# Normalisation further ahead, a reordered step-size chain, and two products moved from GpSimd to ScalarE in a fused state-space and mixture-of-experts layer

## The chip, the cores and the metric

The kernel runs on one core of a Trainium2 chip. The metric is the device time of one execution in microseconds; the median of three runs is used. The engines are TensorE (PE; PEld is its weight load), VectorE (DVE), ScalarE (ACT), GpSimd (POOL) and SyncE (SP), which work through their own instruction queues and wait for each other on semaphores.

## The reference

The layer takes u of shape 8 x 512 x 128, normalises each row, and adds two branches to the input: a state-space attention and a routed feed-forward network. Cut to what is computed:

```python
xn = layernorm(x)                                  # no weights
z, x, Bg, Cg, dd_dt, dd_A, trap, angles = split(xn @ W_in)
a  = minimum(-softplus(dd_A), -1e-4);  dt = softplus(dd_dt + dt_bias);  adt = a * dt
theta = cumsum(angles * dt)                        # over the sequence
K = rope(rmsnorm(Bg) + B_bias, theta);  Q = rope(rmsnorm(Cg) + C_bias, theta)
beta = sigmoid(trap);  g1 = beta * dt;  g2 = (1 - beta) * exp(adt) * dt_prev
# chunks of the sequence, 4 heads of 64:  y = intra-chunk + exp(ell) * Q @ state
#   state <- chunk_decay * state + weighted outer products of x and K
y = (y + D * x) * silu(z);   attn = y @ W_out
logits = xn @ w_router.T;  top-2 experts of 8, softmax over the two
h = gelu(xn @ w_up[e] + b_up[e]);  ffn = sum of gate * (h @ w_down[e] + b_down[e])
out = x + attn + ffn
```

## The kernel before, in words

The 4096 rows are 32 tiles of 128 (T = 32), in 8 batches of four tiles (B = 8, TB = 4; a batch is one sequence of 512). Each engine's program is one Python function that writes its instructions in the order in which they run; all order is by hand, with named semaphores. Nothing is planned by a scheduler.

**Start and projections.** SyncE loads x (256 KB a batch), W_in between the second and third batch of x, then zeroes the DRAM buffer for the routed rows (5 MB). ScalarE's queue loads small weights, all bias rows broadcast over the partitions (`rowp`, 644 KB), W_out and b_up. VectorE takes row statistics (`row_stats`, L700), and `row_scales` makes the reciprocal root in two halves of 16 tiles, with ScalarE's square root (`root`, L485) in its middle. ScalarE normalises (`normalise`, L493). A batch of normalised rows is split into two fp16 parts, the high by VectorE (`high`, L734), the low by GpSimd (`low`, L352); TensorE transposes both (`turn`, L1131), ScalarE and VectorE copy them out (`high_out` L498, `low_out` L738). TensorE then projects a tile with three products each for 316 and 256 columns (`three`, L1120 to L1122); ScalarE copies the first out (`project_out`, L503), VectorE takes statistics of the second (`bc_squares`, L743). ScalarE normalises two batches ahead, a tile behind each copy, and TensorE turns batch i+1 between the second and third tile of batch i.

**Step sizes, angles and routing.** Over all tiles at once, VectorE computes softplus (an exponential on ScalarE and a series, L799 to L844), the B and C scales with a square root (L810 to L818), the routing (L865 to L943), and reduces rotation angles that TensorE has summed (`reduce_turns`, L901). ScalarE rounds the angles (`turns`, L550) and makes sines and cosines (`sine_cosine`, L555 to L559). The routing ends in slot indices (`sidx`, L943). GpSimd scatters the rows with them, one indirect DMA for each tile and choice (`send`, L411): 16 before the recurrence, and 48 spread over its first half.

**Recurrence.** Tiles run in order, batches 0 to 3 before the feed-forward network and 4 to 7 behind it. For a tile VectorE biases and rotates K and Q of the next tile (`add_bias` L982, `rotate` L992 to L998), makes z's gate and the weighted x (L1016 to L1019), the masked scores (L1024), the outputs (L1030 to L1044) and the gating product (L1047). TensorE makes the inter-chunk and state products, z and x, the intra-chunk products, the transposes of K and Q (L1191), scores (L1199) and the output product. ScalarE scales the inter-chunk output with four copies of 64 columns (L612), copies z and x (L584, L585), normalises B and C (L578, L579), copies the transposes out (L589, L590), and makes the decay exponentials (L573). GpSimd makes the state decay (`std`, L392, tiles 1 and 2 of a batch), the skip term D times x (`xc`, L399; `coef` also holds a diagonal term) and the causal mask (L402), then its scatters. In the second half it gathers expert results instead (L420) and adds the input (L433); ScalarE scales gathered rows (`stage_places`, L641) and VectorE combines them (`combine`, L1057).

**Feed-forward network.** Between the halves, 39 blocks of 256 routed rows go through their expert; the change does not touch it.

Of the kernel before, what the change touches and what calls it, by code (L numbers as in the profile page):

```python
# [13 lines left out]
P = 128  # L14
# [28 lines left out]
N_SS, N_DT, N_DECE, N_SMALL = 6, 26, 27, 40  # L43
# [4 lines left out]
def build(nc, x, w_in, cols, rows, w_out, w_up, b_up, w_dn, b_dn, out):  # L48
# [6 lines left out]
    with ExitStack() as ctx:  # L55
# [3 lines left out]
        def sem(name):  # L59
# [38 lines left out]
        kappa = sb("kappa", [P, NH])  # L98

# [91 lines left out]
            "down_mm", "y_lo", "y_copied", "combine1", "combine2", "x_again", "x_added", "sidx_made", "go", "ident_low", "root_table")}  # L191
# [30 lines left out]
        def _(sp):  # L222
# [74 lines left out]
        def _(pool):  # L297
# [87 lines left out]
            def recurrence(first, last, moves):  # L385
                for i in range(first, last):
                    for j in range(TB):
                        n = i * TB + j
                        if j in (1, 2):

                            pool.wait_ge(S["st_made"], i * 3 + j + 1)
                            pl.tensor_tensor(heads(std[:, :]), heads(st[:, (j - 1) % 2, :]), tok(cd[:, bass.ds(i * (TB * NH) + j * NH, NH)], HD), ALU.mult  # L392
                                             ).then_inc(S["st_decayed"], 1)
# [5 lines left out]
                        pl.tensor_tensor(heads(xc[:, j % 2, :]), heads(xs_raw[:, j % 2, :]), tok(coef[:, bass.ds(i * (TB * NH) + j * NH, NH)], HD), ALU.mult  # L399
                                         ).then_inc(S["xc_made"], 1)  # L400
# [69 lines left out]
        def _(act):  # L470
# [7 lines left out]
            act.dma_start(rowp[:, :], rows.partition_broadcast(P)).then_inc(S["rows_in"], 16)  # L478
            act.dma_start(wo[:, :, :], w_out.rearrange("(c p) d -> p c d", p=P)).then_inc(S["wo_in"], 16)
            act.dma_start(bu[:, :], b_up).then_inc(S["bu_in"], 16)  # L480

            def root(half):
                at = slice(half * T // 2, (half + 1) * T // 2)
                act.wait_ge(S["ln_chain"], 12 * half + 6)
                sc.activation(ln_t[:, at], ve[:, at], ACT.Sqrt).then_inc(S["ln_sqrt"], 1)  # L485

            def normalise(i, j):
                if j == 0:
                    act.wait_ge(S["ln_chain"], 12 * (i // (B // 2)) + 12)
                    if i >= 2:  # L490
                        act.wait_ge(S["rows_lo"], i - 1)
# [42 lines left out]
            sc.activation(omega[:, 0:TH].rearrange("p (t h) -> p t h", h=NH), trap, ACT.Exp).then_inc(S["small_act"], 1)  # L534
            act.wait_ge(S["ell_mm"], 1)
# [26 lines left out]
            turns(1)  # L562
            act.wait_ge(S["route"], R_DIFF)
            sc.activation(rt_m2[:, :], rt_m2[:, :], ACT.Exp).then_inc(S["rt_exp"], 1)
            for n in range(B):
# [36 lines left out]
            def recurrence(first, last, moves):  # L602
              for i in range(first, last):
                for j in range(TB):
                    t, nxt = i * TB + j, i * TB + (j + 1)
                    if j:
# [6 lines left out]
                        a.then_inc(S["y_a"], 1)  # L613
                    moves(i, j)
# [71 lines left out]
        def _(dve):  # L686
# [15 lines left out]
            def row_scales(half):  # L702

                at, c = slice(half * T // 2, (half + 1) * T // 2), 12 * half
                dve.wait_ge(S["stats_done"], (half + 1) * T // 2)
# [3 lines left out]
                v.tensor_tensor(m_, me, mo, ALU.add).then_inc(S["ln_chain"], 1)  # L709
                v.tensor_tensor(n_, me, mo, ALU.subtract).then_inc(S["ln_chain"], 1)  # L710
# [620 lines left out]
```

## Time and profile before

| | us |
|---|---|
| median of three runs | 541.22 (540.73 to 542.11) |
| profiled execution | 544.15 |
| its span | 542.3 |
| VectorE busy | 433.0 (80%) |
| TensorE busy | 392.9 (72%) |
| ScalarE busy | 306.8 (57%) |
| GpSimd busy | 280.9 (52%) |

The span runs from the first to the last instruction of one profiled execution; the execution's own time has a little more around it. A row of the timeline gives the start, the time of a merged group of instructions, engine, line of the kernel, operation, tiles and shapes, and in brackets the idle time of the engine before it and what ended it. The pitch of a group is the time from the start of one instruction to that of the next, which is shorter than the time of one, because instructions overlap. Start times are in microseconds from the span's start.

### The profile page before, as it was taken

How to read it: one execution, taken by the hardware profiler on the slowest of the kernel's cores; microseconds unless marked ns; L12 is line 12 of the kernel's file. 1: busy time of each engine (PE TensorE's matmuls, PEld its weight loads, DVE VectorE, ACT ScalarE, POOL GpSimd, SP SyncE). 2: the span in 40 equal slices, each digit the busy share in tenths (PEclk: the TensorE clock that was granted, in tenths of full speed). 3: DMA queues.
4: the chain of work that ended last, by engine and by line, in shares of the span. 5: the costliest groups of instructions: out<-in, count | busy, mean ns of one | idle time of the engine just before them, and what ended most of it. 6: DMA issues, size and time to landing. Idle time of an engine off the chain costs nothing.

```text
span 542.3 us, 10257 instructions
## 1 busy us (share of the span) xinstructions
PE 392.9 (72%) x2968; PEld 327.3 (60%) x2968; DVE 433.0 (80%) x956; ACT 306.8 (57%) x854; POOL 280.9 (52%) x354
## 2 busy tenths in 40 slices
PE   1477438577878888862899999996597676778860
PEld 1345325366767676752778888885486575667760
DVE  3755697855899999966788878885568999998985
ACT  1476415933566666675666666664265656564751
POOL 6144324578668686870122222222677677777724
PEclk9999859856799999995999999999567988996977
DMA  9900005112112222235333334332722212222205
GB/s 264 389 2 1 1 9 190 35 48 77 58 50 69 70 67 70 60 104 147 73 93 80 98 81 94 87 86 76 196 59 65 61 57 62 56 69 55 69 11 155
DMA packets 51301, 46.04 MB, mean 85 GB/s; under 512 B 26560, under 2 KB 39504, under 8 KB 51248
## 3 DMA queue, kind: packets, MB, share of 16 engines
q1 hardware_dynamic: 44512, 30.92, 20.0%
q0 software_dynamic: 6032, 13.52, 8.7%
q10 hardware_dynamic: 704, 0.94, 0.6%
q8 instruction: 27, 0.44, 0.3%
q14 instruction: 26, 0.21, 0.1%
HBM read 23.52 MB, written 16.72 MB: 74 GB/s over the span
## 4 chain that ended last, share of the span: by engine, by line
PE 33%; DVE 31%; issue 9%; ACT 7%; POOL 4%; DMA 2%; ACTq 1%; DVEq 0%; SPq 0%; POOLq 0%
PE bank L1278 5%; PE bank L1199 4%; PE bank L1191 3%; DVE yg L1047 3%; DVE kq L982 3%; DVE hh L1080 3%; POOL rows_by_expert L411 3%; PE bank L1217 2%; PE bank L1279 2%; PE bank L1260 2%; DVE mm L1024 2%; PE bank L1234 2%; PE bank L1262 2%; PE bank L1261 2%; PE bank L1223 2%
## 5 line engine op out<-in xcount | busy, mean ns | idle before, releaser
L420 POOL DMA_INDIRECT hf<-results_by_expert,sidx x64 | 70.1, 1096 | 35.1 <-issue 17.6
L455 POOL DMA_DIRECT2D results_by_expert<-kq x39 | 28.1, 720 | 107.3 <-DVE kq L1087 103.6
L411 POOL DMA_INDIRECT rows_by_expert<-x_all,sidx x64 | 68.0, 1062 | 20.6 <-issue 16.9
L659 ACT ACTIVATE hf<-bank,bu 128x256 f32<-128x256 f32 x156 | 61.5, 474 | 20.2 <-PE bank L1262 13.0
L1278 PE MATMUL bank<-proj,hh 128*128 x312 | 58.1, 273 | 7.1 <-DVE hh L1080 6.5
L982 DVE TENSOR_TENSOR kq<-bcn,rowp 128x512 f32<-128x512 f32 x66 | 49.6, 791 | 10.1 <-ACT bcn L579 5.5
L1080 DVE TENSOR_TENSOR hh<-hf,hh 128x512 f16<-128x512 f32 x78 | 54.0, 692 | 2.7
L1279 PE MATMUL bank<-proj,hh 128*128 x312 | 55.7, 219 | 0.0
L1199 PE MATMUL bank<-kqt 128*128 128x128 f32 x264 | 43.9, 319 | 11.8 <-ACT kqt L589 10.4
L1260 PE MATMUL bank<-rp,x_all 128*128 128x256 f16 x156 | 43.9, 281 | 11.4 <-DMA rp<-rows_by_expert 11.4
L1191 PE MATMUL bank<-ident,kq 128*128 128x128 f32 x264 | 39.6, 299 | 16.3 <-DVE kq L998 16.1
L1078 DVE CAST hh<-hf 128x512 f16<-128x512 f32 x78 | 33.5, 430 | 20.2 <-ACT hf L659 19.2
L1199 PEld LDWEIGHTS bank<-kqt 128*128 128x128 f32 x264 | 39.1, 227 | 16.4 <-ACT kqt L589 13.8
L1191 PEld LDWEIGHTS bank<-ident,kq 128*128 128x128 f32 x264 | 33.0, 158 | 19.3 <-DVE kq L998 19.3
L1261 PE MATMUL bank<-rp,x_all 128*128 128x256 f16 x156 | 43.7, 280 | 0.0
L1262 PE MATMUL bank<-rp,x_all 128*128 128x256 f16 x156 | 43.7, 280 | 0.0
L573 ACT ACTIVATE em<-ee,nell 128x128 f32<-128x128 f32 x132 | 42.3, 398 | 0.0
L1234 PEld LDWEIGHTS bank<-xg,mm 128*128 128x128 f32 x256 | 38.0, 214 | 6.8 <-issue 1.9
L1278 PEld LDWEIGHTS bank<-proj,hh 128*128 128x128 f16 x312 | 30.5, 98 | 16.5 <-issue 13.6
L1223 PE MATMUL bank<-xw,kq 128*128 128x64 f32 x192 | 30.1, 308 | 12.7 <-DVE xw L1018 12.4
L589 ACT COPY kqt<-bank 128x512 f32<-128x512 f32 x33 | 19.4, 586 | 35.2 <-PE bank L1191 35.1
L1120 PE MATMUL bank<-wh,xh 128*128 128x316 f16 (+1 forms) x97 | 33.5, 346 | 7.8 <-ACT xh L498 4.2
(266 smaller groups left out, 1116.9 us busy)
## 6 DMA issues: line engine op xcount, KB each, us to landing
el<-ell_rows SPq DMA_DIRECT2D x36, 256.0 KB, 3.2
rows_by_expert<-cs SPq DMA_DIRECT2D x1, 5120.0 KB, 17.0
results_by_expert<-kq POOLq DMA_DIRECT2D x39, 128.0 KB, 2.5
x_all<-x SPq DMA_DIRECT2D x8, 256.0 KB, 7.8
proj<-x SPq DMA_DIRECT2D x8, 256.0 KB, 4.8
out<-cs SPq DMA_DIRECT2D x8, 256.0 KB, 2.5
rp<-rows_by_expert SPq DMA_TRANSPOSE x78, 2.6
hh<-w_up SPq DMA_DIRECT2D x2, 512.0 KB, 8.5
```

The source lines that it names most:

```text
L411: pool.indirect_dma_start(xg_dram, bass.IndirectOffsetOnAxis(ap=sidx[:, n:n + 1], axis=0), halves[:, t, :, :].rearrange("p q n -> p (q n)" ...
L420: pool.indirect_dma_start(gb[par][:, t, k, :], None, yg_dram, bass.IndirectOffsetOnAxis(ap=sidx[:, 4 * n + 2 * t + k:4 * n + 2 * t + k + 1 ...
L659: g = sc.activation(hf[:, half, c * RB:(c + 1) * RB], up_banks[par][half][:, c * RB:(c + 1) * RB], ACT.Gelu, bias=bu[:, 2 * half + c:][:, ...
L982: s = v.tensor_tensor(k4[:, q], bcn[:, q * P:(q + 1) * P].unsqueeze(1).to_broadcast([P, NH, P]), b4[:, q], ALU.add)
L1080: v.tensor_tensor(l, f, h, ALU.subtract).then_inc(S["h_lo"], 1)
L1191: m = te.transpose(bank[2 + q][:, h * P:(h + 1) * P], kq[:, par, (q * NH + h) * P:(q * NH + h + 1) * P], ident[:, :])
L1199: m = te.matmul(bank[4][:, h * P:(h + 1) * P], kqt[:, 0, h * P:(h + 1) * P], kqt[:, 1, h * P:(h + 1) * P], start=True, stop=True)
L1260: te.matmul(ps, w_hi, xgt[:, r, 0, :], start=True, stop=False)
L1261: te.matmul(ps, w_hi, xgt[:, r, 1, :], start=False, stop=False)
L1262: m = te.matmul(ps, w_lo, xgt[:, r, 0, :], start=False, stop=True)
L1278: te.matmul(ps, h, w[:, bass.ds(e2, 2 * P)], start=(c == 0), stop=False)
L1279: te.matmul(ps[:, 0:P], l, w[:, bass.ds(e2, P)], start=False, stop=False)
```

## The change

- *Loads.* ScalarE's queue loads only the first 256 columns of the bias rows; the rest, W_out and b_up move to SyncE's queue behind x.
- *Row scales* in three groups: tiles 0 to 7, 8 to 15, 16 to 31. The first chain runs behind eight statistics; the statistics of tiles 16 to 31 are taken inside batch 0 of the projections, four behind each tile, and their scales behind that batch.
- *Normalisation* runs ten tiles ahead of the copies (two are made before the first copy); VectorE's high part moves from the end of a batch behind its second tile.
- *Step sizes.* The exponential's input is made first, its table is loaded by a one-element exponential behind the projections, and the square root of the B and C scales comes behind the exponentials. The five steps from that root move behind the third angle reduction. The last `bc_sums` and the bias and W_out preparation move.
- *Angles.* TensorE sums angles of batches 0 and 1 before the routing counts, batch 2 before the shift products; VectorE's reciprocals and trapezoid weights move behind the first two angle reductions; ScalarE's second `turns` moves behind the gate exponential.
- *Recurrence.* State decay and D times x move from GpSimd to ScalarE, as four scaled copies of 64 columns each.

```diff
+LN_GROUPS = (slice(0, 8), slice(8, 16), slice(16, 32))
 # SyncE, behind x
+            sp.dma_start(rowp[:, 2 * P:], rows[2 * P:].partition_broadcast(P)).then_inc(S["rows_in"], 16)
+            sp.dma_start(wo[:, :, :], w_out.rearrange("(c p) d -> p c d", p=P)).then_inc(S["wo_in"], 16)
+            sp.dma_start(bu[:, :], b_up).then_inc(S["bu_in"], 16)
 # GpSimd, recurrence
-                        if j in (1, 2):
-                            pool.wait_ge(S["st_made"], i * 3 + j + 1)
-                            pl.tensor_tensor(heads(std[:, :]), heads(st[:, (j - 1) % 2, :]), tok(cd[...], HD), ALU.mult).then_inc(S["st_decayed"], 1)
                         pool.wait_ge(S["e_exp"], n + 1)
                         pool.wait_ge(el_in[(j + 1) % TB], (i + (1 if j < TB - 1 else 2)) * 16)
-                        pool.wait_ge(S["x_copied"], i * TB + (j + 1) + 1)
-                        pl.tensor_tensor(heads(xc[:, j % 2, :]), heads(xs_raw[:, j % 2, :]), tok(coef[...], HD), ALU.mult).then_inc(S["xc_made"], 1)
 # ScalarE, projections
+            normalise(2, 0)
+            normalise(2, 1)
             for i in range(B):
                 for j in range(TB):
                     project_out(i, j)
-                    if i + 2 < B:
-                        normalise(i + 2, j)
+                    m = i * TB + j + 10
+                    if m < T:
+                        normalise(m // TB, m % TB)
                     if j == 2 and i + 1 < B:
                         high_out(i + 1)
+                if i == 0:
+                    root(2)
+            sc.activation(exp_warm[:, 0:1], ones[:, 0:1], ACT.Exp).then_inc(S["exp_table"], 1)
-            act.wait_ge(S["small"], N_SS)
-            sc.activation(r_t[:, :, :], ss[:, :, :], ACT.Sqrt).then_inc(S["small_act"], 1)
+            act.wait_ge(S["small"], N_Q8)
             sc.activation(e8[:, :, :], q8[:, :, :], ACT.Exp).then_inc(S["small_act"], 1)
...
+            act.wait_ge(S["small"], N_SS)
+            sc.activation(r_t[:, :, :], ss[:, :, :], ACT.Sqrt).then_inc(S["small_act"], 1)
 # ScalarE, recurrence, behind the inter-chunk copies
+                    if j in (1, 2):
+                        act.wait_ge(S["st_made"], i * 3 + j + 1)
+                        for h in range(NH):
+                            c = slice(h * HD, (h + 1) * HD)
+                            a = sc.activation(std[:, c], st[:, (j - 1) % 2, c], ACT.Copy, scale=cd[...])
+                        a.then_inc(S["st_decayed"], 1)
+                    if t >= 2:
+                        act.wait_ge(S["y_b"], t)
+                    act.wait_ge(S["x_copied"], t + 2)
+                    for h in range(NH):
+                        c = slice(h * HD, (h + 1) * HD)
+                        a = sc.activation(xc[:, j % 2, c], xs_raw[:, j % 2, c], ACT.Copy, scale=coef[...])
+                    a.then_inc(S["xc_made"], 1)
 # VectorE, projections
-            row_stats(0, T // 2)
-            row_scales(0)
+            row_stats(0, 2 * TB)
+            both_scales(0)
...
             for i in range(B):
                 for j in range(TB):
                     bc_squares(i, j)
+                    if i == 0:
+                        row_stats(16 + 4 * j, 20 + 4 * j)
+                    if j == 1 and i + 2 < B:
+                        high(i + 2)
                     if j == 2 and i + 1 < B:
                         low_out(i + 1)
-                if i + 2 < B:
-                    high(i + 2)
+                if i == 0:
+                    row_scales(2, 0)
+                    row_scales(2, 1)
 # TensorE, angles
             theta(0)
+            theta(1)
             pe.wait_ge(S["route"], R_CHOSEN)
...
+            theta(2)
-            pe.wait_ge(S["om_shift"], 5)
+            pe.wait_ge(S["om_shift"], 4)
```

## Rows read from the trace of the kernel before

**Rows 1.** The page, busy time by engine.
```profile
PE 392.9 (72%) x2968; PEld 327.3 (60%) x2968; DVE 433.0 (80%) x956; ACT 306.8 (57%) x854; POOL 280.9 (52%) x354
```

**Rows 2.** Table by stage: stretch, length, busy PE, PEld, DVE, ACT, POOL, clock, DMA.
```profile
126.00:236.00 110.00, 91.23 (x659) 80.07 (x660) 102.35 (x225) 68.46 (x218) 80.74 (x86) 0.92 0.21 65
...
126.00:137.00 11.00, 10.62 (x48) 9.98 (x49) 7.80 (x17) 3.97 (x14) 8.52 (x10) 0.50 0.29 83
...
516.50:527.30 10.80, 7.63 (x43) 6.77 (x41) 9.40 (x17) 5.54 (x19) 2.80 (x5) 0.68 0.03 8
```

**Rows 3.** Timeline of the start: start us, us, engine, line, operation, tiles, [idle before].
```profile
4.46 1.64 DVE L700 BATCH_NORM_STATS2 stats<-x_all 128x6 f32<-128x128 f32 x8
...
10.57 1.78 DVE L700 BATCH_NORM_STATS2 stats<-x_all 128x6 f32<-128x128 f32 x8 [4.48 <-DMA x_all<-x]
...
15.02 1.65 ACT L493 ACTIVATE ee<-x_all,nmr,rstd 128x128 f32<-128x128 f32 x4 [1.37 <-DVE nmr L730]
...
21.09 0.42 PE L1120 MATMUL bank<-wh,xh 128*128 128x316 f16 x1 [1.57 <-DVE xl L738]
```

**Rows 4.** The timeline of the projections, all engines.
```profile
30.78 0.62 PE L1131 MATMUL bank<-ident,x_all 128*128 128x128 f16 x8 [0.77 <-POOL x_all L352]
...
34.46 0.42 ACT L503 COPY proj<-bank 128x316 f32<-128x316 f32 x1 [0.28 <-PE bank L1122]
...
38.03 0.57 ACT L498 COPY xh<-bank 128x512 f16<-128x512 f16 x1
...
38.49 0.43 ACT L503 COPY proj<-bank 128x316 f32<-128x316 f32 x1
...
38.81 0.51 ACT L493 ACTIVATE ee<-x_all,nmr,rstd 128x128 f32<-128x128 f32 x1
...
39.60 0.42 ACT L503 COPY proj<-bank 128x316 f32<-128x316 f32 x1 [0.28 <-PE bank L1122]
...
62.03 0.42 ACT L503 COPY proj<-bank 128x316 f32<-128x316 f32 x1 [0.31 <-PE bank L1122]
```

**Rows 5.** The chain of waits behind the projections: start, us, what.
```profile
64.79 0.33 DVE el L799
...
66.56 1.28 ACT L530
...
68.31 0.30 DVE el L821
...
75.75 0.29 DVE adt L844
```

**Rows 6.** The groups by line: one reduction of the projection stage.
```profile
L748 DVE TENSOR_REDUCE bc<-em 128x4 f32<-128x512 f32 x8 | 5.4, 677 | 0.8 <-POOL em L359 0.8
```

**Rows 7.** The timeline of VectorE from slot indices to first output.
```profile
102.27 0.20 DVE L943 CAST sidx<-slot 128x64 int32<-128x64 f32 x1
...
125.21 0.42 DVE L1030 TENSOR_TENSOR y<-bank,xc 128x256 f32<-128x256 f32 x1 [5.84 <-POOL xc L399]
```

**Rows 8.** Timeline of ScalarE: copies of the transposes, inter-chunk copies.
```profile
189.40 0.59 ACT L589 COPY kqt<-bank 128x512 f32<-128x512 f32 x1 [1.13 <-PE bank L1191]
...
193.03 0.93 ACT L612 ACTIVATE y<-bank,expell 128x64 f32<-128x64 f32 x4 [0.57 <-PE bank L1217]
...
239.56 0.59 ACT L589 COPY kqt<-bank 128x512 f32<-128x512 f32 x1 [1.15 <-PE bank L1191]
...
391.69 0.58 ACT L589 COPY kqt<-bank 128x512 f32<-128x512 f32 x1
...
527.28 0.59 ACT L589 COPY kqt<-bank 128x512 f32<-128x512 f32 x1
```

**Rows 9.** Line L1047 (min/median/max ns), and a burst on VectorE and GpSimd.
```profile
L1047 DVE TENSOR_TENSOR yg<-y,sz x32: 414/426/3116, 125.9 to 527.3; 128x256 f32<-128x256 f32 x32
...
516.50 3.12 DVE L1047 TENSOR_TENSOR yg<-y,sz 128x256 f32<-128x256 f32 x1
...
517.45 0.61 POOL L399 TENSOR_TENSOR xc<-xs_raw,coef 128x256 f32<-128x256 f32 x1
```

More of the change, by code:

```diff
@@ L477, in _, with root @@
             act.dma_start(colp[:, :], cols).then_inc(S["cols_in"], 16)
[L478 to L484, printed above, removed]
+            act.dma_start(rowp[:, 0:2 * P], rows[0:2 * P].partition_broadcast(P)).then_inc(S["nw_in"], 16)
+            def root(g):
+                at = LN_GROUPS[g]
+                act.wait_ge(S["ln_chain"], 12 * g + 6)
                 sc.activation(ln_t[:, at], ve[:, at], ACT.Sqrt).then_inc(S["ln_sqrt"], 1)
@@ L700, in row_stats, with row_scales @@
                     v.bn_stats(stats[:, t * 6:(t + 1) * 6], x_all[:, t * P:(t + 1) * P]).then_inc(S["stats_done"], 1)
-            def row_scales(half):
-                at, c = slice(half * T // 2, (half + 1) * T // 2), 12 * half
-                dve.wait_ge(S["stats_done"], (half + 1) * T // 2)
+            def row_scales(g, part):
+                at, c = LN_GROUPS[g], 12 * g
+                if part == 0:
+                    dve.wait_ge(S["stats_done"], at.stop)
                 sv = stats[:, :].rearrange("p (t s) -> p t s", s=6)
@@ L799, in _ @@
             n = step(v.tensor_tensor(v8[:, :, :], pr[:, :, C_DT:C_DT + 2 * NH], bias8[:, :].unsqueeze(1).to_broadcast([P, T, 2 * NH]), ALU.add))
+            after(n)
+            n = step(v.scalar_tensor_tensor(out=q8[:, :, :], in0=v8[:, :, :], scalar=-1.0, in1=v8[:, :, :], op0=ALU.mult, op1=ALU.min))
+            assert n == N_Q8
+            n = step(v.tensor_scalar(v8[:, :, :], v8[:, :, :], 0.0, None, ALU.max))
             n = step(v.tensor_tensor(squares, bv[:, 1:5:3, :], bv[:, 1:5:3, :], ALU.mult))
-            after(2)
-            n = step(v.scalar_tensor_tensor(out=q8[:, :, :], in0=v8[:, :, :], scalar=-1.0, in1=v8[:, :, :], op0=ALU.mult, op1=ALU.min))
+            after(n)
             n = step(v.scalar_tensor_tensor(out=squares, in0=bv[:, 2:6:3, :], scalar=1.0 / P, in1=squares, op0=ALU.mult, op1=ALU.add))
-            n = step(v.tensor_scalar(v8[:, :, :], v8[:, :, :], 0.0, None, ALU.max))
-            after(4)
+            after(n)
             n = step(v.tensor_scalar(squares, squares, EPS, None, ALU.add))
@@ L908, in _ @@
             rstep(v.tensor_tensor(gate[:, 1, :], gate[:, 0, :], rt_m2[:, :], ALU.mult))
-            reduce_turns(1)
+            dve.wait_ge(S["ell_mm"], 2)
+            dve.wait_ge(S["om_shift"], 5)
+            n = step(v.tensor_tensor(gg[:, 0:TH], bank[4][:, 0:TH], beta[:, 0:TH], ALU.add))
+            after(n)
+            n = step(v.tensor_tensor(gg[:, 0:TH], gg[:, 0:TH], dt_all[:, 0:TH], ALU.mult))
+            n = step(v.tensor_tensor(beta[:, 0:TH], beta[:, 0:TH], dt_all[:, 0:TH], ALU.mult))
             rstep(v.memset(reset[:, :], 1.0))
@@ L916, in _ @@
             rstep(v.tensor_tensor_scan(upto[:, :], reset[:, :], cnt[:, :], 0.0, ALU.mult, ALU.add))
+            reduce_turns(2)
+            dve.wait_ge(S["small_act"], 4)
+            n = step(v.reciprocal(r_bc[:, :, :], r_t[:, :, :]))
+            after(n)
+            n = step(v.tensor_tensor(r_t[:, :, :], r_bc[:, :, :], r_bc[:, :, :], ALU.mult))
+            after(n)
+            n = step(v.tensor_tensor(r_t[:, :, :], r_t[:, :, :], ss[:, :, :], ALU.mult))
+            after(n)
+            n = step(v.tensor_scalar(r_t[:, :, :], r_t[:, :, :], -0.5, 1.5, ALU.mult, ALU.add))
+            after(n)
+            n = step(v.tensor_tensor(r_bc[:, :, :], r_bc[:, :, :], r_t[:, :, :], ALU.mult))
+            after(n)
             ut = upto[:, :].rearrange("p (e t) -> p e t", e=NE)
@@ L1174, in _ @@
             te.matmul(bank[3][:, 0:T * NE], ones[:, :], mm[:, 0:T * NE], start=True, stop=True).then_inc(S["rt_mm"], 1)
[L1175 removed]
+            theta(2)
+            pe.wait_ge(S["om_shift"], 4)
             te.matmul(bank[4][:, 0:TH], shift[:, :], omega[:, 0:TH], start=True, stop=False)
             te.matmul(bank[4][:, 0:TH], wrap[:, :], omega[:, NH:TH + NH], start=False, stop=True).then_inc(S["ell_mm"], 1)
[L1178 removed]
+            for n in range(3, B):
                 theta(n)
```

93 lines of the change are left out of this document (42 added, 51 removed).

## Prediction, written before the change was run

> **What bounds the kernel now.** I read the page's busy shares first: VectorE is the busiest engine at 80% and none is full [rows 1], so the kernel is a row of stages with different limits. The table by stage comes next: in the first recurrence VectorE is busy for 102.35 of 110 us, so there it is the bound [rows 2]. The timeline and the chain of waits tell the other stages, and the reader is to see four things in them.
>
> Start: the statistics of tiles 0 to 7 are done at 6.1 us, but one chain of row scales covers 16 tiles, so VectorE idles 4.48 us for x, ends the next eight at 12.35, the first normalisation starts at 15.02 and the first projection at 21.09 [rows 3].
>
> Projections: a batch of four tiles takes 5.14 us (34.46 to 39.60), although a tile comes out every 0.73 us at the end of the stage (0.42 of copy, 0.31 of wait). The eight transposes of a batch sit in TensorE's queue behind its second tile and wait 0.77 us there: for the batch's last normalisation, VectorE's fp16 copy and GpSimd's difference, one after the other [rows 4].
>
> Step-size chain: from the end of the last projection copy (62.45 [rows 4]) to the first step behind the exponential at 68.31, with a square root and a table load of 1.28 us on the way, and on to 76.04 [rows 5].
>
> Recurrences: the first tile waits 5.84 us for GpSimd's D times x, which is queued behind 16 scatters [rows 7]. Later GpSimd's elementwise instructions hold VectorE up: a gating product whose median is 0.43 takes 3.12 us beside a burst of them [rows 9].
>
> **The change, part by part.** All times are of the profiled execution (span 542.3 us, 544.15 with what lies around it).
>
> *Row scales and normalisation.* Eight tiles are done at 6.1 as now; the chain of scales takes 15.02 - 12.35 = 2.67 us, and I give it the same for a narrower group. So normalisation starts at 8.8 and projection, 6.07 us on as now, at 14.9 [rows 3]. The weights must be there by then; the early queues are lighter, because 0.66 MB (bias rows, W_out, b_up) go behind x on SyncE's queue. They are moved past nothing but the 5 MB of zeros, which come some 2 us later and are wanted only at the scatters: no cost. Before its first copy out ScalarE now waits for the second group's scales: four statistics (0.22 each), the chain (2.67), two normalisations (0.41 each), 4.4 in all from 14.5, when VectorE is through with the first projection's operands, put the first copy at 18.9.
>
> With normalisation two tiles further ahead the transposes find their data. What is left in a batch's ring is two projections (1.46), the transposes (0.62), a third projection (0.73), its copy (0.32: 38.49 to 38.81), a normalisation (0.41), the fp16 copy-out (0.46: 38.03 to 38.49) and 0.15 of handovers: 4.15 us, or 3.75 where no normalisation is left (batches 5, 6) [rows 3, 4]. Batch 0 also carries 16 statistics (3.5 on VectorE) and the third chain of scales, whose root stops ScalarE's copies: I take 6.0, and 4.6 for batch 1. Sum: 18.9 + 6.0 + 4.6 + 3 x 4.15 + 2 x 3.75 + 2.6 for the last batch = 52.0 against 62.45: **-10.4**. Bounds: from batch 2 on the batches keep 5.14 and the end is 57.8 (-4.6); they take TensorE's 3.6 alone, 50 (-12.5).
>
> *Step-size chain.* Behind the last copy come one reduction (0.62 of its 0.68 [rows 6]), the add (0.33 [rows 5]), the min and the exponential on the same 256 columns (0.43 each by that row) and 0.5 of handovers: 2.3 us where it was 5.86 (62.45 to 68.31). **-3.5**. The exponential's table is loaded behind the last copy, beside that VectorE work; without the cover it costs up to its 1.28: bounds -2.2 and -3.8. The two loads around the square root lie beside the 7.4 us of VectorE steps up to 75.75 [rows 5].
>
> *Angles and routing.* VectorE gets the last reduction (0.6) and two short adds earlier, and in the middle the five steps of the B and C scales, which ran beside the table load between 66.56 and 68.31 (1.75 at most) [rows 5]; reciprocals and trapezoid weights move behind the first angle reductions. TensorE's shift products move behind the angle sums of batches 1 and 2; what waits for them, the trapezoid weights, is itself moved later. VectorE's work there is no smaller. In my schedule of the queues the first sine starts a little earlier, the third to fifth angle reductions wait for VectorE, and the slot indices come 26.7 us after 76.04 instead of 26.4 (102.47 [rows 7]): **+0.3**, bounds -2 and +3.
>
> *First recurrence tiles.* The scatters keep GpSimd until 125.21 less D times x (0.61 [rows 9]) and a handover, 124.5. The changed GpSimd has only a mask to make then. ScalarE makes D times x long before, so tile 0's output and tile 1's scores, state and projection run under the scatters, instead of behind them at TensorE's lower level (granted 0.50, 1.2 GHz, from 126 to 137 [rows 2]). Laid out queue by queue, the transposes of tile 3 end 3.3 us nearer to the slot indices: **-3.3**, bounds -1 and -6.
>
> *State decay and D times x on ScalarE.* The nearest row for four 64-wide scaled copies is the four of the inter-chunk term: 0.93 together, a pitch of 0.2, so 0.8 a group [rows 8]. ScalarE gets 0.8 in each tile and 0.8 more in two of four. In the tile at 189.40 the inter-chunk copies begin 3.63 us behind the copy of the transposes [rows 8]. Behind them stand 0.8 of their own, now 0.8 and 0.8, and four copies of z, x, B and C (1.1): the next transposes are copied 7.15 us on, in tiles 1 and 2 of a batch. VectorE's instructions at their undisturbed length add up to 6.4, 6.4, 6.2 and 6.0 in the four kinds of tile (6.8 with stalls, by 102.35 over some 15 tiles [rows 2]). So tiles 1 and 2 become ScalarE's: 7.15 + 7.15 + 6.6 + 6.4, with what masks still disturb, = 27.3 against 28.7 (189.40 to 239.56 is seven tiles, 7.17 each [rows 8]). Over 13 tiles -4.5; I take **-4**, bounds +1 (pitch 0.3, nearer to wider copies) and -6.
>
> In the second recurrence 15 tiles take 9.04 each (391.69 to 527.28 [rows 8]). A tile also has two gate copies on ScalarE (0.6), two combinations on VectorE (0.6), and GpSimd's bursts of add, D times x and mask at 0.6 to 0.7 each. Without D times x and decay a burst of 1.3 stays in tiles 2 and 3 of a batch and a mask in the others: 7.75 + 7.75 + 8.35 + 8.0 = 31.9, or 120 for 15 tiles. To that I add 4 for the cold first tile, as now, and half of some 10 us that tiles at a lower clock cost now (the one behind the 3.12 us product was granted 0.68 and took 10.8 [rows 2, 9]): 129 against 135.6. As the cut in bursts may save more than the masks' share I counted, I take **-8**, bounds 0 (every clock loss stays, pitch 0.3) and -14.
>
> Two rules speak to these terms. [Rows 9] show the product held for longer than several GpSimd instructions together. The Trainium skill, "SBUF — State Buffer", section "Who interferes with whom", says that the loser is blocked for one whole instruction of the other engine; by that the rest of a burst costs 0.65 and not 1.3, and the sum would be 5 us lower. The row decides against it. For the copies [rows 8] show 0.2 a piece. The Trainium skill, "ScalarE: Activation LUTs", section "What ACT_TABLE_LOAD costs", gives 186 + 93 + 0.833 ns a column less 93 of overlap, as an estimate 0.24; by that the sum would be some 5 us higher.
>
> **Sum.** -10.4 - 3.5 + 0.3 - 3.3 - 4 - 8 = -28.9: the profiled execution would take 515.3. The median shown is 541.22, 2.9 under that execution, so I forecast 512.3.
>
> **Rivals.** *ScalarE eats the recurrences' gain*: its inserted copies bind every tile, and both recurrences come out even: 541.2 - 16.9 = 524. For it: it has the longest ring in half of the tiles. Against: the stalls it removes are longer than its copies. *Bursts vanish*: GpSimd, no longer waiting for x, runs its masks where VectorE reads PSUM, and no clock is lost: -14 there, 506. Against: gathers tie it to the end of VectorE's tile. *Slow projections*: new holes between 15 and 26 us leave TensorE at its lower level for the whole stage, 0.7 more a tile: the stage ends near 70, 533 in all. Against: the last tiles' 0.73 is full speed, with waits among them [rows 4]. *Slower*: TensorE waits 0.7 longer for the copied transposes in the 16 ScalarE-bound tiles, and its clock falls as it did behind the 3.12 us product (10.8 instead of 8, some 3 us). All 16: 512.3 + 48 = 560; it decides from ten such tiles on. Against: that hole was 2.7 us long. *The change does not reach the end*, because scatters and gathers fix it: 541. Against: the scatters start with the slot indices and move with them.
>
> **Chances.** Forecast (506 to 518) 0.50; ScalarE 0.20; bursts vanish 0.13; slow projections 0.05; no effect 0.04; slower 0.08. The range 501 to 526 leaves out the last three and edges of the others. Faster by over 0.3% (what a measurement can tell from no change) 0.88, within it 0.04, slower 0.08.
>
> **What would show it.** First normalisation near 8.8, first projection near 14.9, last projection copy near 52 with batches of 4.15; 2.3 us from there to the exponential's use; slot indices 26.7 us behind the chain; no wait of VectorE for D times x in the first tile; copied transposes 7.15 apart in tiles 1 and 2. It is wrong if batches stay at 5, if table loads stand in the chain, or if ScalarE's copies have a pitch of 0.3.

## The result, and the profile after

Ten runs of the changed kernel have a median of 518.61 us (513.35 to 521.98), ten of the kernel before, in the same rounds, 542.37 (538.29 to 547.82). The ratio is 0.956 (95% interval 0.952 to 0.960). The forecast was 512.3 with a range of 501 to 526: direction and range held, and the gain was a fifth smaller than forecast, just outside the band of 506 to 518. The profiled execution went from 544.15 to 520.65 us (span 542.3 to 518.9), 23.4 in span where the sum said 28.9.

The busy shares of the page of the changed kernel; beside [rows 1], 45 us of work has moved onto ScalarE and 35 off GpSimd:

```profile
PE 383.7 (74%) x2968; PEld 321.1 (62%) x2968; DVE 416.4 (80%) x968; ACT 351.9 (68%) x1051; POOL 246.1 (47%) x306
```

The timeline of the changed kernel, all engines (start us, duration us, engine, line, operation, tiles, idle before). The rows answer, from top to bottom, to [rows 3, 4, 5, 7, 8]:

```profile
8.48 1.38 DVE L744 TENSOR_SCALAR ln_t<-ln_t 128x8 f32<-128x8 f32 x1
...
10.30 1.65 ACT L486 ACTIVATE ee<-x_all,nmr,rstd 128x128 f32<-128x128 f32 x4 [2.49 <-DVE nmr L748]
...
19.53 0.40 ACT L496 COPY proj<-bank 128x316 f32<-128x316 f32 x1
...
30.36 0.42 ACT L496 COPY proj<-bank 128x316 f32<-128x316 f32 x1 [0.28 <-PE bank L1154]
...
34.55 0.42 ACT L496 COPY proj<-bank 128x316 f32<-128x316 f32 x1 [0.28 <-PE bank L1154]
...
35.09 0.61 PE L1163 MATMUL bank<-ident,x_all 128*128 128x128 f16 x8
...
53.16 0.42 ACT L496 COPY proj<-bank 128x316 f32<-128x316 f32 x1 [0.31 <-PE bank L1154]
...
53.66 1.27 POOL L364 TENSOR_TENSOR em<-proj 128x512 f32<-128x512 f32 x1 [2.06 <-ACT proj L496]
...
54.09 1.11 DVE L826 TENSOR_TENSOR el<-proj,bias 128x256 f32<-128x256 f32 x1
...
56.50 0.29 DVE L839 TENSOR_SCALAR el<-el 128x256 f32<-128x256 f32 x1
...
63.93 0.29 DVE L862 TENSOR_TENSOR adt<-el,dt_all 128x128 f32<-128x128 f32 x1
...
91.14 0.20 DVE L975 CAST sidx<-slot 128x64 int32<-128x64 f32 x1
...
110.18 0.42 DVE L1062 TENSOR_TENSOR y<-bank,xc 128x256 f32<-128x256 f32 x1 [1.93 <-PE bank L1268]
...
178.95 0.59 ACT L591 COPY kqt<-bank 128x512 f32<-128x512 f32 x1
...
182.58 0.93 ACT L614 ACTIVATE y<-bank,expell 128x64 f32<-128x64 f32 x4 [0.57 <-PE bank L1251]
183.39 1.07 ACT L620 ACTIVATE std<-st,cd 128x64 f32<-128x64 f32 x4
184.34 1.06 ACT L627 ACTIVATE xc<-xs_raw,coef 128x64 f32<-128x64 f32 x4
...
186.41 0.59 ACT L591 COPY kqt<-bank 128x512 f32<-128x512 f32 x1
...
221.72 0.59 ACT L591 COPY kqt<-bank 128x512 f32<-128x512 f32 x1 [0.24 <-PE bank L1225]
...
376.17 0.58 ACT L591 COPY kqt<-bank 128x512 f32<-128x512 f32 x1
...
504.06 0.59 ACT L591 COPY kqt<-bank 128x512 f32<-128x512 f32 x1
```

The reader is to see: batches of projections 4.19 apart (30.36 to 34.55, before 5.14) and transposes that wait for nothing; the last projection copy ending at 53.58; behind it an add that takes 1.11 beside a product of GpSimd; slot indices done at 91.34; tile 0's output no longer waiting for D times x; and in a tile with a state decay one marked wait of ScalarE, with 7.46 from one copy of the transposes to the next (178.95 to 186.41).

From such rows the span divides as follows ("tile 3" is the fourth copy of the transposes, at 146.57 before and 129.38 after, "expert stage" the stretch between the recurrences, from the 17th of these copies to the 18th):

| Stretch | Forecast | Before | After | Change |
|---|---|---|---|---|
| to the end of the last projection copy | -10.4 | 62.45 | 53.58 | -8.9 |
| to the first step behind the exponential | -3.5 | 5.86 | 2.92 | -2.9 |
| to the slot indices | +0.3 | 34.16 | 34.84 | +0.7 |
| to tile 3 | -3.3 | 44.10 | 38.04 | -6.1 |
| 13 tiles of the first recurrence | -4 | 92.99 | 92.34 | -0.7 |
| expert stage | 0 | 152.13 | 154.45 | +2.3 |
| 15 tiles of the second recurrence | -8 | 135.59 | 127.89 | -7.7 |
| rest | 0 | 15.02 | 14.84 | -0.2 |

### The profile page after: what moved, and what is told of

It is laid out like the page before. It is cut to its first block, busy times and chain, and to the rows that moved or that the text cites. A ratio compares the mean times of both kernels' runs of the same rounds, so it can differ in the third digit from the quotient of the medians.

```text
span 518.9 us, 10449 instructions
## 1 busy us (share of the span) xinstructions
PE 383.7 (74%) x2968; PEld 321.1 (62%) x2968; DVE 416.4 (80%) x968; ACT 351.9 (68%) x1051; POOL 246.1 (47%) x306
## 4 chain that ended last, share of the span: by engine, by line
PE 34%; DVE 30%; ACT 17%; issue 11%; POOL 3%; DMA 3%; ACTq 1%; DVEq 0%; SPq 0%; POOLq 0%
PE bank L1233 5%; DVE hh L1112 5%; PE bank L1312 4%; PE bank L1251 4%; ACT xc L627 4%; DVE hh L1110 3%; POOL rows_by_expert L406 3%; PE bank L1225 3%; ACT y L614 2%; PE bank L1280 2%; PE bank L1313 2%; ACT kqt L591 2%; ACT hf L674 2%; ACT std L620 2%; PE bank L1294 2%
## 5 line engine op out<-in xcount | busy, mean ns | idle before, releaser
L1233 PE MATMUL bank<-kqt 128*128 128x128 f32 x264 | 42.0, 308 | 16.5 <-ACT kqt L591 14.4
L1294 PE MATMUL bank<-rp,x_all 128*128 128x256 f16 x156 | 44.5, 285 | 11.7 <-DMA rp<-rows_by_expert 11.7
L1014 DVE TENSOR_TENSOR kq<-bcn,rowp 128x512 f32<-128x512 f32 x66 | 42.4, 684 | 10.6 <-ACT bcn L581 5.5
L1233 PEld LDWEIGHTS bank<-kqt 128*128 128x128 f32 x264 | 36.2, 212 | 23.1 <-ACT kqt L591 19.8
L1295 PE MATMUL bank<-rp,x_all 128*128 128x256 f16 x156 | 44.2, 283 | 0.0
L1296 PE MATMUL bank<-rp,x_all 128*128 128x256 f16 x156 | 44.2, 283 | 0.0
L1225 PEld LDWEIGHTS bank<-ident,kq 128*128 128x128 f32 x264 | 32.5, 156 | 15.8 <-DVE kq L1030 15.6
L1257 PE MATMUL bank<-xw,kq 128*128 128x64 f32 x192 | 28.8, 299 | 10.0 <-DVE xw L1050 10.0
L397 POOL TENSOR_SCALAR_AFFINE_SELECT ee<-el 128x512 f32<-128x512 f32 x32 | 22.2, 694 | 27.9 <-ACT em L575 27.7
```

The lines of the kernel that those rows point to most:

```text
L1225: m = te.transpose(bank[2 + q][:, h * P:(h + 1) * P], kq[:, par, (q * NH + h) * P:(q * NH + h + 1) * P], ident[:, :])
L1233: m = te.matmul(bank[4][:, h * P:(h + 1) * P], kqt[:, 0, h * P:(h + 1) * P], kqt[:, 1, h * P:(h + 1) * P], start=True, stop=True)
L1294: te.matmul(ps, w_hi, xgt[:, r, 0, :], start=True, stop=False)
L1295: te.matmul(ps, w_hi, xgt[:, r, 1, :], start=False, stop=False)
L1296: m = te.matmul(ps, w_lo, xgt[:, r, 0, :], start=False, stop=True)
```

## Experiments

All are made from the changed kernel. The times of kernels run together are compared by their ratios to the kernel before.

**State decay and D times x back on GpSimd.**

```diff
-  act: std[:, c] = st[:, c] * cd      (4 copies, tiles 1 and 2)
-  act: xc[:, c] = xs_raw[:, c] * coef (4 copies, every tile)
+  pool: std = st * cd   (one product, ahead of the wait for e_exp)
+  pool: xc = xs_raw * coef (one product, ahead of the mask)
```

> The changed kernel with state decay and D times x back on GpSimd, in their old places, so that the front part of the change stands alone. Theory (the sum of the prediction, with the terms as measured): the slot indices come as early as in the changed kernel (91 us); the first tile waits again for D times x behind the scatters, some 3 of the 6 us of the first tiles are lost; tiles take 7.15 in the first recurrence and 9.0 in the second, as before, so 0.7 and 7.7 more. Sum 518.6 + 3 + 0.7 + 7.7 = 530. Rival: the recurrences' gain comes from the front (an earlier start changes how scatters, masks and transfers meet the tiles) and not from the move to ScalarE: 519 to 521, with second-recurrence tiles near 8.5.

Measured: 530.96 us, ratio 0.975 (0.967 to 0.982), beside 0.956 (0.952 to 0.960) with the copies on ScalarE. So by medians about half of the gain, 11.6 of 23.8 us, is the front's, by the ratios 2.5 of 4.4 per cent, and the rest the move's. The split is rough: the six executions lie between 525.65 and 536.35, the widest spread of all changed versions. The time is the theory's 530, but in the profiled execution (527.32) the first tiles lose 1.8 us for its 3 and the second recurrence 3.8 for its 7.7. The rival's 519 to 521 fall. The timeline of VectorE in this run, the first tile's output:

```profile
114.95 0.42 DVE L1056 TENSOR_TENSOR y<-bank,xc 128x256 f32<-128x256 f32 x1 [5.83 <-POOL xc L402]
```

The old wait is back, 5.83 long. Yet tile 3 comes 39.9 us behind the slot indices, not 44.1 as before. The table by stage, first of the kernel before, then of this run, for 24 to 40 us behind the slot indices (length; busy PE, PEld, DVE, ACT, POOL; clock; DMA share; GB/s):

```profile
126.47:142.47 16.00, 15.14 (x67) 13.73 (x68) 12.41 (x25) 6.76 (x22) 12.75 (x15) 0.50 0.26 79
```

```profile
116.20:132.20 16.00, 13.85 (x98) 12.22 (x98) 15.62 (x31) 9.05 (x31) 13.76 (x17) 0.92 0.26 88
```

Both have the same instructions in this stage and nearly the same hole in TensorE's work ahead of this stretch (a wait of 3.70 us before, 3.65 here). In the profiled execution of before the granted clock then stayed at 0.50 (1.2 GHz), here it was 0.92. So 4.2 of the 6.1 us of the first tiles go with the clock that this execution of before was granted, and 1.8 (39.86 to 38.04) are left to the missing wait; in the other versions with D times x on ScalarE tile 3 comes 36.5 to 38.1 us behind, so up to 3.4. Of the second recurrence's 7.7 us, 3.9 are there without the move as well (15 tiles in 131.73). The table by stage, taken tile by tile (from one copy of the transposes to the next), puts these 3.9 down to the clock and not to the front: nine tiles were granted the full clock (1.00) in both and take 8.29 us each before and 8.31 in this run, and the six others 61.0 together before and 56.9 here. In the changed kernel seven tiles at the full clock take 7.85 each (none is the last of a batch; without those, before has 8.25). What the move does there is to end the long holds. The view of the gating product by line (min, median and max ns), in the changed kernel and in this run:

```profile
L1079 DVE TENSOR_TENSOR yg<-y,sz x32: 414/425/1140, 110.9 to 503.6; 128x256 f32<-128x256 f32 x32
```

```profile
L1073 DVE TENSOR_TENSOR yg<-y,sz x32: 414/426/3120, 115.6 to 510.5; 128x256 f32<-128x256 f32 x32
```

The longest product is 1.14 us with the copies on ScalarE, and 3.12 again without, as in [rows 9].

**The state decay alone back on GpSimd.**

```diff
-  act: std[:, c] = st[:, c] * cd      (4 copies, tiles 1 and 2)
+  pool: std = st * cd   (one product, ahead of the wait for e_exp)
```

> The changed kernel with the state decay alone back on GpSimd; D times x stays on ScalarE. Theory: tiles 1 and 2 of a batch are ScalarE's ring (7.45 apart); without four copies of 1.07 it is 6.5, and VectorE's 6.4 to 6.7 and a burst of decay and mask on GpSimd (some 0.6 of holding) decide: 7.0 apart, so 3 us off the first recurrence; in the second the decay stands behind gathers in GpSimd's queue and costs 0.5 in half of the tiles: 519 in all, between 515 and 523. Rival: ScalarE's ring is not what sets 7.45 (VectorE's wait for it is covered elsewhere): then the copied transposes stay 7.45 apart in those tiles and the bursts come on top, 523 to 526.

Measured: 522.93 us, ratio 0.967 (0.962 to 0.972), and 13 tiles of the first recurrence in 98.4 us (7.57 each) instead of 92.3. The theory's 7.0 holds in tile 1 of a batch (6.94 to 7.18) and falls in tile 2 (8.2 to 8.45); the rival, by which both would stay at 7.45, falls too. The timeline of this run, GpSimd, VectorE and TensorE:

```profile
179.19 0.72 POOL L396 TENSOR_TENSOR std<-st,cd 128x256 f32<-128x256 f32 x1 [1.59 <-DVE st L1070]
179.47 0.72 DVE L1077 TENSOR_TENSOR yg<-y,sz 128x256 f32<-128x256 f32 x1
179.87 0.82 POOL L401 TENSOR_SCALAR_AFFINE_SELECT ee<-el 128x512 f32<-128x512 f32 x1
180.11 1.72 DVE L1012 TENSOR_TENSOR kq<-bcn,rowp 128x512 f32<-128x512 f32 x2
180.52 1.07 PE L1231 MATMUL bank<-kqt 128*128 128x128 f32 x8
...
184.05 0.87 DVE L1024 TENSOR_TENSOR rp<-kq,cs 128x256 f32<-128x256 f32 x1
...
188.90 2.05 PE L1231 MATMUL bank<-kqt 128*128 128x128 f32 x8 [0.46 <-issue]
```

The decay starts as soon as VectorE has made the state, and the mask follows: VectorE's next three products take 0.7 us longer (0.72 and 1.72 for 0.42 and 1.29). Around the next mask (184.64 to 185.41) two rotations take 0.87 and 0.85 for 0.42, and TensorE waits 1.29 us for what follows them. Behind that wait its granted clock is 0.50 (1.2 GHz), and its eight score products take 2.05 us instead of the 1.07 of the tile before. Three of the 13 tiles were granted 0.78 to 0.79 here; in the changed kernel all 13 have 1.00. A ring on ScalarE that is too long by 0.5 us is better than that.

**D times x ahead of the inter-chunk copies.**

```diff
   for j in range(TB):
+      act: xc (4 copies)
       if j: act.wait_ge(inter_mm); y1 (4 copies)
       if j in (1, 2): std (4 copies)
-      act: xc (4 copies)
```

> The changed kernel with one group of ScalarE's queue moved: D times x ahead of the inter-chunk copies and the decay, where ScalarE waits 0.57 us for TensorE in each of tiles 1 to 3. Theory (ScalarE's ring sets tiles 1 and 2): the 0.57 is filled, these tiles come 6.9 apart instead of 7.45, some 1.1 us a batch, 8 us over both recurrences: 511. Rival: VectorE, with 6.4 us of work and the transposes behind its rotation, is the bound as soon as ScalarE's ring is shorter by 0.2, or the inter-chunk copies now come later and VectorE waits for them instead: 516 to 519.

Measured: 509.60 us (506.74 to 512.98), ratio 0.942 (0.937 to 0.948): the theory, to 1.4 us. ScalarE's timeline in a tile with a decay:

```profile
177.32 0.59 ACT L591 COPY kqt<-bank 128x512 f32<-128x512 f32 x1
...
180.11 0.27 ACT L648 COPY cs<-bank 128x128 f32<-128x128 f32 x1
180.27 1.06 ACT L613 ACTIVATE xc<-xs_raw,coef 128x64 f32<-128x64 f32 x4
181.24 0.91 ACT L621 ACTIVATE y<-bank,expell 128x64 f32<-128x64 f32 x4
182.02 1.07 ACT L627 ACTIVATE std<-st,cd 128x64 f32<-128x64 f32 x4
...
184.26 0.59 ACT L591 COPY kqt<-bank 128x512 f32<-128x512 f32 x1
```

The 0.57 us of waiting for TensorE is gone, and the copies of the transposes come 6.94 apart instead of 7.46; 13 tiles take 89.0 us instead of 92.3, the 15 of the second recurrence 122.8 instead of 127.9. The tiles of a batch without a decay stay as they were (6.84 and 6.67 for 6.87 and 6.67). With that ScalarE's ring is shown to be the bound of tiles 1 and 2.

**GpSimd's fills of padding.** The 8-column multiply-add at 8.48 took 1.38 us while GpSimd filled padding; the same line later took 0.17.

```diff
+  pool.wait_ge(ln_chain, 11)   (9 in the second run, 8 in the third)
   pool: 15 fills of padding
```

> The changed kernel with GpSimd's sixteen fills of padding held until VectorE has passed the last 8-column instruction but two of the first row scales (one wait ahead of them; nothing else differs). Theory (that instruction took 1.38 us instead of 0.17 because GpSimd filled memory beside it): it takes 0.17, the first normalisation begins at 9.1 instead of 10.3, the first projection copy at 18.3 instead of 19.5, and the end comes 1.2 earlier: 517.4. Rival: the projection's weights (converted at 11.85 to 12.9) or the fp16 copies, now beside the fills, are what the first projection waits for: the first copy out stays at 19.3 or later, 518.6.

Measured: 517.36 us, ratio 0.957 (0.952 to 0.961), not to be told from the changed kernel. The multiply-add took 0.17 and the first projection copy came at 17.91. But four of the other runs here, which leave the fills where they were, have 0.17 and 17.85 to 17.93 as well: they reach the line at 8.0 to 8.1, ahead of the fills (8.25), and the profiled execution of the changed kernel reached it at 8.48, in their midst. So the 1.2 us belong to that execution.

> The changed kernel with GpSimd's sixteen fills of padding held until VectorE's 8-column product that stands ahead of the 8-column multiply-add of the first row scales (the instruction that took 1.38 us instead of 0.17) is through, so that both start together. Theory (VectorE is held until a whole run of GpSimd instructions is over, as by the bursts of the recurrence): the multiply-add takes 1.2 to 1.5 us. Rival (it is held for one instruction of the other engine): 0.3 to 0.4 us. Third: the 1.38 had another cause: 0.17. Time of the whole kernel: 518 to 519 by the first, 517.4 by the others.

This one misfired: the fills stand behind two DMA issues in GpSimd's queue and began at 8.25, when the multiply-add (7.80 to 7.97) was over; 516.84 us in the one run. So the fills were put ahead of those issues and released by the step that stands two ahead of the multiply-add:

> The changed kernel with GpSimd's fifteen fills of padding ahead of its two small weight loads, and started by the step that stands two ahead of the 8-column multiply-add of the first row scales, so that GpSimd is filling memory when that instruction is issued (the run before had them too late). Theory (VectorE is held until the whole run of fills is over, as in the profiled execution of the changed kernel): the multiply-add takes 1.2 to 1.6 us; the products of two operands ahead of it and behind it stay at 0.17. Rival (it is held for one instruction of the other engine): 0.3 to 0.8 us. Third: the 1.38 had another cause: 0.17.

518.32 us in the one run. Its timeline, GpSimd and VectorE:

```profile
9.70 0.17 DVE L743 TENSOR_TENSOR ln_t<-ln_t,ve 128x8 f32<-128x8 f32 x1
9.79 0.19 POOL L341 MEMSET zero<- 16x128 f32 x1 [3.22 <-DVE ln_t L741]
9.90 1.50 DVE L745 TENSOR_SCALAR ln_t<-ln_t 128x8 f32<-128x8 f32 x1
...
11.29 0.09 POOL L349 MEMSET nell<- 128x4 f32 x1
```

The multiply-add was held 1.50 us, to the end of the fifteenth fill (11.29 + 0.09), though no single fill is longer than 0.56. The theory holds, the rival of one instruction falls. The Trainium skill, "SBUF — State Buffer", section "Who interferes with whom", lists which VectorE instructions share ports with GpSimd; it says that a one-operand scalar form can, and that a product of two operands does not meet a GpSimd that only writes. The traces agree (1.50 at 9.90; a product of two operands took 0.17 at 8.28 in the changed kernel, inside the fills that began at 8.25). The other rule that the Trainium skill gives there, that whoever issues first has the shared ports for the whole instruction and blocks the other, was read in the prediction as a wait for one instruction; here and in [rows 9] the hold lasted through a run of them, and the measurement decides.

**The chain as before.**

```diff
-  act: exp(e8), exp(beta), exp(omega), sqrt(r_t); table loads beside VectorE
+  act: sqrt(r_t), exp(e8), exp(beta), exp(omega)
+  dve: last reduction, bias copies, W_out halving ahead of the chain
+  dve: five steps of the B and C scales ahead of the first step behind exp
```

> The changed kernel with the step-size chain alone as before: square root ahead of the exponential, the five steps of the B and C scales inside the chain, no early table load, and the last reduction, the bias copies and the halving of W_out behind the projections; projections, angles and recurrences stay changed. Theory: the time from the last projection copy to the first step behind the exponential goes from 2.9 back to 5.9 us, and the slot indices come that much later, less the 0.7 that the changed order costs further down: 2.3 to 3 us in all, 521 to 521.5. Rival: the cover that the change uses (table load beside VectorE's work) is there in the old order too, or later waits absorb the difference: slot indices no more than 1 us later, 519.

Measured: 518.75 us, ratio 0.957 (0.953 to 0.962): the rival. VectorE's timeline, and the table by stage for the chain and for the angles, of this run:

```profile
58.72 0.29 DVE L844 TENSOR_SCALAR el<-el 128x256 f32<-128x256 f32 x1
```

```profile
52.86:66.44 13.58, 0.00 (x0) 0.00 (x0) 11.69 (x34) 2.36 (x6) 1.50 (x2) 0.66 0.00 0
66.44:91.28 24.84, 22.23 (x77) 14.07 (x77) 22.93 (x52) 17.15 (x34) 13.87 (x33) 0.91 0.36 119
```

The same two stages of the changed kernel:

```profile
53.58:64.22 10.64, 0.00 (x0) 0.00 (x0) 10.06 (x25) 5.33 (x10) 1.51 (x2) 0.64 0.00 0
64.22:91.34 27.12, 22.73 (x77) 14.44 (x77) 24.14 (x58) 17.17 (x34) 13.89 (x33) 0.89 0.32 108
```

The first step behind the exponential is 5.86 us behind the last projection copy again (52.86 to 58.72), and the chain ends 2.9 later. But the angles are then 2.3 us shorter: VectorE has 34.6 us of work from the last copy to the slot indices in this run and 34.2 in the changed kernel. The change took five steps and a reduction out of the shadow of ScalarE's table load and put them into a stage where VectorE is busy for 24.1 and TensorE for 22.7 of 27.1 us. That this is why nothing is gained is argued; shown is that undoing it costs nothing.

**Eight tiles ahead.**

```diff
-  normalise(2, 0); normalise(2, 1), ahead of the first copy
-  m = i * TB + j + 10; high(i + 2) behind the batch's second tile
+  m = i * TB + j + 8;  high(i + 2) behind the batch's fourth tile
```

> The changed kernel with normalisation eight tiles ahead of the projections' copies, as before, instead of ten, and VectorE's fp16 copy at a batch's end, as before; the three groups of row scales stay. Theory (the transposes of a batch wait for its last normalisation): the batches go from 4.2 us back to 5.1, some 0.95 in each of six, the last projection copy comes 5.5 us later and so does the end: 524. Rival: the batch's time is set by ScalarE's and TensorE's own work with three groups, and the look-ahead of two tiles buys nothing: batches of 4.2 to 4.4, 519.

Measured: 527.00 us, ratio 0.972 (0.967 to 0.978): the theory, and 3 us more. The timeline of this run, TensorE and ScalarE:

```profile
34.94 0.57 ACT L491 COPY xh<-bank 128x512 f16<-128x512 f16 x1
...
37.98 0.62 PE L1161 MATMUL bank<-ident,x_all 128*128 128x128 f16 x8 [0.77 <-POOL x_all L357]
...
40.08 0.57 ACT L491 COPY xh<-bank 128x512 f16<-128x512 f16 x1
...
59.13 0.42 ACT L496 COPY proj<-bank 128x316 f32<-128x316 f32 x1 [0.31 <-PE bank L1152]
```

The transposes wait their 0.77 us again [rows 4], batches are 5.14 apart again, and the last projection copy ends at 59.55. Of the gain to that point the look-ahead is 6.0 and the groups of scales with the lighter early queues 2.9; beside the six executions with the changed projections in which the fills held nothing up (the last copy ends at 51.95 to 53.30 there) the look-ahead is 6.2 to 7.6. Its first two batches take 9.48 and 6.53 us here and 5.70 and 5.13 in the changed kernel; as the first copy comes 2.1 us earlier (15.82 for 17.91 with the fills held back), some 3 us of the look-ahead's worth lie there, which the theory did not count.

**Versions that combine.**

```diff
   the changed kernel, D times x ahead, fills held back, and
+  exponential's table loaded behind the copy of tile 23
+  reduction for batch 6 behind the chain
+  pool: last product waits for chain step 2    (second run: step 7)
```

> The changed kernel with D times x ahead of the inter-chunk copies, the fills of padding held back, and three edits at the end of the projections: the exponential's table is loaded behind the copy of tile 23 instead of behind the last, the reduction for batch 6 goes behind the chain beside that of batch 7, and GpSimd's last product waits until the chain's second step. Theory: 509.6 (D times x ahead, as measured) less 0.5 for the fills (they met VectorE in one profiled execution of three) less 1.6 for the chain (exponential used 1.3 us behind the last copy instead of 2.9): 507.5. Rival: the earlier table load holds the projection copies up by its 1.28 us and the product lands on the chain's later steps: 509.6 or more.

> The version with all edits together, but GpSimd's last product starts behind the first step after the exponential, beside VectorE's reciprocal of 1.75 us, instead of behind the chain's second step. Theory: the first step behind the exponential comes 2.0 us behind the last projection copy instead of 2.85; the chain ends 0.9 earlier; but the angle stage behind it is full of VectorE's and ScalarE's work and gives most of that back (as the run with the chain as before showed): 506 to 507.5, not to be told from the version before. Rival: the reciprocal is held by the product and takes 2.4: nothing gained in the chain either.

Measured: 506.99 (505.42 to 512.70), ratio 0.938 (0.932 to 0.943), and 507.51 (505.71 to 509.52), 0.938 (0.933 to 0.943). Both are some 2% below the changed kernel; from D times x ahead alone they can't be told. The first is the theory's 507.5, but without its 1.6 us from the chain, as the rows show. The timelines of the first and of the second, VectorE and GpSimd:

```profile
54.60 1.35 POOL L367 TENSOR_TENSOR em<-proj 128x512 f32<-128x512 f32 x1 [3.25 <-DVE el L832]
54.86 1.18 DVE L837 SCALAR_TENSOR_TENSOR ss<-bc_stats,ss 128x64 f32<-128x64 f32 x1
...
56.18 0.29 DVE L843 TENSOR_SCALAR el<-el 128x256 f32<-128x256 f32 x1
```

```profile
56.79 0.29 DVE L843 TENSOR_SCALAR el<-el 128x256 f32<-128x256 f32 x1
57.11 1.75 DVE L845 RECIPROCAL el<-el 128x256 f32<-128x256 f32 x1
57.24 1.27 POOL L367 TENSOR_TENSOR em<-proj 128x512 f32<-128x512 f32 x1 [4.37 <-DVE el L843]
```

In the first the product only moved its hold from the add (0.42 us here, 1.11 in the changed kernel) to another step (1.18 us for 64 columns, 0.27 in the second), and the exponential was used 2.85 us behind the last copy: nothing gained. Beside the reciprocal the product holds nothing (1.75, as without it), and the use comes at 1.93, as expected; the end does not show it, as expected too.

## Why the prediction was right in sum, step by step

The sum came near partly by luck: the first tiles gave 2.8 us more than forecast, for a cause outside the change, and the first recurrence 3.3 less.

**Normalisation ahead: right.** Batches of 4.15 forecast, 4.19 measured; look-ahead as the cause shown. Of the 1.5 us missing in the profiled pair 1.2 are the fills; in six more executions with these projections, where the multiply-add took 0.17, the last copy ended at 51.95 to 53.30, against 52.0 forecast. There the first copy came 1.0 or more earlier than forecast (17.6 to 17.9 for 18.9), and the batches gave it back: batch 1 alone took 5.1 to 6.1 for 4.6.

**Step-size chain: right in its place, without effect at the end.** To the use of the exponential it gave 2.9 for 3.5: the add priced at 0.33 took 1.11, because one reduction less ahead of it brought it beside GpSimd's last product (1.27 at 53.66); with that product moved it took 0.42. The sum took 3.5 here and charged 0.3 behind it. "VectorE's work there is no smaller" named the danger; it was in fact 1.65 us larger (24.14 for 22.49 in the angles by the table by stage). The row below is the kernel before's:

```profile
76.04:102.47 26.43, 23.32 (x77) 14.31 (x77) 22.49 (x51) 16.61 (x34) 13.55 (x33) 0.90 0.33 112
```

To the slot indices, chain and angles together came out at -2.3, where -3.2 was forecast. With the chain undone 1.6 of it stays (38.4 us in that run); executions with the changed chain spread from 37.5 to 38.9 there, so the chain's part can't be told from nothing.

**First tiles: too small a forecast, for a cause outside the change.** 1.8 of the 6.1 us (up to 3.4 by other versions) are the mechanism forecast at 3.3; 4.2 go with the clock of the one profiled execution of before. The forecast had counted TensorE's lower level there as part of the kernel; the run with both products on GpSimd has the same late work at 0.92.

**First recurrence: the step that failed.** "The nearest row for four 64-wide scaled copies is the four of the inter-chunk term: ... a pitch of 0.2." Those read TensorE's results in PSUM; the new ones read SBUF. Measured: 0.93 for four from PSUM (0.315 for one), 1.06 and 1.07 for four from SBUF (0.35 for one), a pitch of 0.24. The Trainium skill, "ScalarE: Activation LUTs", section "What ACT_TABLE_LOAD costs", stood in the prediction with an estimate of 0.24 worked out from its figures; the runs agree for copies from SBUF and not for those from PSUM. So tiles 1 and 2 take 7.45 and not 7.15. The other two kinds take 6.87 and 6.67 and not 6.6 and 6.4, and that is not the pitch: with D times x ahead they stay at 6.84 and 6.67. There the 0.4 us that the forecast added to VectorE's own 6.2 and 6.0 "with what masks still disturb" was too little; what fills the rest stays open. Each of the two is about half of the miss (0.6 and 0.5 us a batch), and the gain was 0.7 instead of 4. This is where most of the missing 5.5 us lies. That ScalarE's ring decides in tiles 1 and 2 was right. The rival "ScalarE eats the recurrences' gain" was right on the size in this recurrence, though the copies do not bind every tile as it says.

**Second recurrence: right in size, by other parts than forecast.** 7.7 for 8. The forecast had 1.6 us from tiles at the full clock (135.6 less 4 and 10, to 120), 5 from the clock and 1.4 as an allowance. Measured, tiles at the full clock went from 8.29 to 7.85, some 6 us over 15 tiles: the ended holds are worth more than was priced. What the tiles below it lose (their time less 8.29 or 7.85 each) went from 11.2 to 10.1 only. This last part is chance: in the profiled executions of other versions with the same program there it is 3.2 to 15.6, and the stage takes 123.2 to 129.1.

**Expert stage: a term left out.** +2.3 us, and no instruction differs there. In the other profiled executions of changed versions it takes 151.9 to 155.0. Both values lie within what single executions spread, which one profiled pair can't average out.

**Two slips that decide nothing.** The hole of TensorE behind the 3.12 us product, which the rival "slower" has as 2.7 us, was 3.05 by the trace of before. "Slow projections" with an end near 70 makes 530 by the prediction's own sum, not 533; neither happened.

## What to carry to other kernels

Price an added operation by a row with the same engine, width and source memory; a row that differs in the source alone was a sixth too cheap, 0.3 us in each tile with two groups, and that was half of what the first recurrence missed. Work taken off a chain is only gained if the stage that it lands in has slack on that engine: add up the engine's work over both stages. And before work is given to a third engine, look for the hole in its queue: putting the new copies where ScalarE waited for TensorE was worth 9.0 us by the medians and 7.5 by the ratios, with not one instruction fewer. Last, a profile is one execution: compare the granted clock of the stretch in both before a difference is credited to the change.

## What was not expected of the hardware

VectorE is held by a whole run of GpSimd's fills: 1.50 us, ended only by the last of fifteen (each at most 0.56). A product of two operands on the same 8 columns took 0.17 beside them (8.28 in the changed kernel). A reciprocal of 256 columns ran its 1.75 us undisturbed beside the same GpSimd product that, placed elsewhere, held a 64-column step for 1.18.

Behind 24 us of nearly the same work (TensorE busy for 11.15 and 11.20 us, with a wait of 3.70 and 3.65 at the end), the granted clock over the next 16 us was 0.50 in one execution, of the kernel before, and 0.92 in another, with both products back on GpSimd. What decides between them no run here shows.
